# A graph-attention kernel: the first head pair's weights are split in two halves, and TensorE awaits them half by half

## The diff under test

For the first pair alone, ScalarE and VectorE handle the parts of feature tile 0 first, and the weights after it in two halves of three blocks of rows each (`k0=0, k1=3` and `k0=3, k1=6`). Each half counts `wph_ready` and `wpl_ready` once, so that all later pairs wait for one more. TensorE waits for the first half ahead of tile 0, and for the second ahead of block k = 3 of that tile. The loops skip the feature tile that has been handled already.

```diff
-            def pair_weights_low(i):
-                dve.wait_ge(wph_ready, i + 1)
-                nc.vector.tensor_tensor(wpl[:, :, :], wp_raw, wph[:, :, :].bitcast(F32), ALU.subtract).then_inc(wpl_ready, 1)
+            def pair_weights_low(i, k0=0, k1=KT):
+                dve.wait_ge(wph_ready, i + 2 if i else 1 + k0 // (KT // 2))
+                nc.vector.tensor_tensor(wpl[:, k0:k1, :], wp_raw[:, k0:k1, :], wph[:, k0:k1, :].bitcast(F32), ALU.subtract)\
+                    .then_inc(wpl_ready, 1)
...
-            pair_weights_low(0)
+            x1_low(0, 0)
+            pair_weights_low(0, 0, KT // 2)
+            pair_weights_low(0, KT // 2, KT)
...
-                    if i + 1 < PAIRS and n >= NT:
+                    if i + 1 < PAIRS and n >= NT and (i, n) != (-1, NT):
                         x1_low(i + 1, n - NT)
...
-                nc.scalar.activation(wph[:, :, :], wp_raw, ACT.Copy).then_inc(wph_ready, 1)
+                nc.scalar.activation(wph[:, k0:k1, :], wp_raw[:, k0:k1, :], ACT.Copy).then_inc(wph_ready, 1)
...
-            pair_weights_high(0)
+            x1_high(0, 0)
+            pair_weights_high(0, 0, KT // 2)
+            pair_weights_high(0, KT // 2, KT)
...
-                        x1_high(i + 1, n - NT)
+                        if (i, n) != (-1, NT):
+                            x1_high(i + 1, n - NT)
...
                 if t == 0:
-                    pe.wait_ge(wpl_ready, i + 1)
+                    pe.wait_ge(wpl_ready, i + 2 if i else 1)
...
                 for k in range(KT):
+                    if i == 0 and t == 0 and k == KT // 2:
+                        pe.wait_ge(wpl_ready, 2)
```

More of the change, by code:

```diff
@@ L1478, in out_high, with pair_weights_high @@
                     .then_inc(t_high, 1)
-            def pair_weights_high(i):
+            def pair_weights_high(i, k0=0, k1=KT):
                 if i:
```

## The computation

```python
x1 = jax.nn.relu(x @ W_ah + b_ah)
xs = [jax.nn.relu(gat_conv(x1, src, dst, W, a_s, a_d, b)) for W, a_s, a_d, b in (...3 layers...)]
# in gat_conv
h = (x @ W).reshape(N, H, C)
e = jax.nn.leaky_relu(as_n[src] + ad_n[dst], NEG_SLOPE)
p = jnp.exp(e - m[dst])
out = segment_sum(alpha[:, :, None] * h[src], dst, num_segments=N)
```

## The kernel as it stood

| | |
|---|---|
| median of three timed runs | 1460.84 us (1460.37 to 1461.86) |
| profiled execution, its own time | 1459.77 us |
| its span, first to last instruction | 1457.2 us |
| TensorE busy | 94% of the span |
| VectorE busy | 73% |
| ScalarE busy | 34% |
| mean granted TensorE clock | 0.979 |

### Profiler output for the unedited kernel

How to read it: one execution, slowest core, us unless ns; L and a number is a source line. 1 busy time by engine, 2 the same in 40 slices (tenths; PEclk the granted TensorE clock), 3 DMA queues, 4 the chain that set the end, 5 groups by cost and what they waited for, 6 DMA issues and landing times.

```text
span 1457.2 us, 21232 instructions
## 1 busy us (share of the span) xinstructions
PE 1369.5 (94%) x8204; PEld 1285.9 (88%) x8204; DVE 1063.7 (73%) x1966; ACT 490.2 (34%) x813; POOL 36.5 (3%) x41
## 2 busy tenths in 40 slices
PE   4999899899999789799999999999999999999886
PEld 4965566899999789799999999999999999999875
DVE  6867988599999741477777677767767766778666
ACT  3310122234334420443432433243334324323363
POOL 2100000000000013000000000000000000000000
PEclk9999999999999889899999999999999999999998
DMA  8410000122221274710110120111011011104003
GB/s 231 153 66 0 2 1 1 68 69 86 86 86 54 66 227 126 225 68 1 36 38 14 56 74 1 68 36 39 1 68 47 28 48 44 54 1 136 4 0 106
DMA packets 23428, 91.58 MB, mean 63 GB/s; under 512 B 3549, under 2 KB 4672, under 8 KB 20397
## 3 DMA queue, kind: packets, MB, share of 16 engines
q1 hardware_dynamic: 22417, 88.06, 18.8%
q10 hardware_dynamic: 924, 2.30, 0.6%
HBM read 79.29 MB, written 11.06 MB: 62 GB/s over the span
## 4 chain that ended last, share of the span: by engine, by line
PE 51%; DVE 6%; ACT 2%; issue 0%; DVEq 0%
PE psum L1623 25%; PE psum L101 8%; PE psum L102 8%; PE psum L103 8%; DVE hN L1263 1%; PE psum L1637 1%; DVE prob L1247 1%; PE psum L1677 1%; DVE prob L1241 1%; DVE acc L1372 0%; PE psum L1662 0%; DVE x1l L1270 0%; ACT xn L1504 0%; DVE wpl L1289 0%; ACT prob L1458 0%
## 5 line engine op out<-in xcount | busy, mean ns | idle before, releaser
L1623 PE MATMUL psum<-hN,prob 125*125 125x193 f32 x2400 | 409.0, 327 | 1.5 <-DVE hN L1263 1.5
L1623 PEld LDWEIGHTS psum<-hN,prob 125*125 125x125 f32 x2400 | 395.4, 187 | 2.0 <-issue 1.8
L1458 ACT ACTIVATE prob<-prob,acol 125x1250 f32<-125x1250 f32 x120 | 160.9, 1341 | 381.5 <-DVE prob L1241 381.5
L1247 DVE SCALAR_TENSOR_TENSOR prob<-prob,cnt 125x1250 f32<-125x1250 f32 x120 | 174.7, 1456 | 56.3 <-ACT prob L1458 56.3
L1241 DVE SCALAR_TENSOR_TENSOR prob<-vrow,ncol,urow 125x1250 f32<-125x1250 f32 x120 | 182.0, 1516 | 9.5 <-PE psum L1623 9.5
L704 DVE CUSTOM_DVE_ANT_0 junk<-mask,arow 125x1250 bf16<-125x1250 uint8 x120 | 174.8, 1457 | 3.1
L101 PE MATMUL psum<-woh,xlh 128*125 128x384 f32 x360 | 127.4, 354 | 2.6 <-DVE acc L1285 2.6
L101 PE MATMUL psum<-wph,x1h 128*125 128x384 f32 x330 | 118.9, 360 | 10.5 <-DVE x1l L1270 9.2
L596 PE MATMUL psum<-hot_src,hot_dst 125*125 125x416 bf16 (+1 forms) x588 | 115.8, 352 | 8.1 <-DVE hot_src L426 8.1
L102 PE MATMUL psum<-wol,xlh 128*125 128x384 f32 x360 | 122.9, 341 | 0.0
L103 PE MATMUL psum<-woh,xll 128*125 128x384 f32 x360 | 122.2, 340 | 0.0
(11 more groups left out here) (219 smaller groups left out, 2223.1 us busy)
## 6 DMA issues: line engine op xcount, KB each, us to landing
arow<-scratch_a SPq DMA_DIRECT2D x12, 625.0 KB, 4.0
urow<-scratch_uv SPq DMA_DIRECT2D x12, 625.0 KB, 4.2
vrow<-scratch_uv SPq DMA_DIRECT2D x12, 625.0 KB, 6.3
wq_raw<-in_w_qkv SPq DMA_DIRECT2D x6, 1152.0 KB, 6.8
wp_raw<-in_w_pair SPq DMA_DIRECT2D x6, 1152.0 KB, 7.8
wo_raw<-in_w_out SPq DMA_DIRECT2D x6, 1152.0 KB, 5.7
wl<-in_w_gat SPq DMA_DIRECT2D x4, 1152.0 KB, 7.2
xN<-in_x SPq DMA_DIRECT2D x10, 336.0 KB
```

Source lines behind the costliest of these rows:

```text
L1247: nc.vector.scalar_tensor_tensor(prob[n % RING][:, :], prob[n % RING][:, :], 1.0, cnt[:, n % NT, :], op0=ALU.min, op1=ALU.mult).then_inc(p ...
L1458: nc.scalar.activation(prob[n % RING][:, :], prob[n % RING][:, :], ACT.Exp, bias=acol[:, n // NT, n % NT:n % NT + 1]).then_inc(e_ready, 1)
L1623: last = nc.tensor.matmul(bank(t // 2)[0:P, 193 * (t % 2):193 * (t % 2) + 193], ring[:, t * P:(t + 1) * P], hN[i % 2][:, j, 193 * s:193 * ...
```

## Measured

New time over old: 0.9982, so close to no change.

Over 22 runs each, the changed kernel has a median of 1458.67 us (1457.49 to 1460.75) and the kernel before 1461.06 us (1459.47 to 1463.55). The ratio is 0.9982, 95% interval 0.9976 to 0.9988: 1.8 to 3.5 us faster, by the medians 2.4. That is clear of noise and just under the 0.2% that I had set as what can be told.

The account below looks back on a forecast made before the run. The prediction took TensorE, busy for 94% of the span, to bound the kernel. The 2.30 us earlier start, with waits costing nothing and the clock term zero, gave 1460.84 - 2.30 = 1458.5 us, range 1456.0 to 1460.6.

Parts of the forecast that it names:

- The start: At the section's start, TensorE's first weight load comes at 586.86 instead of 589.16, 2.30 us earlier (bounds 2.1 to 2.5).
- The waits that take over: After the new start, second weight half, `x1l_odd` and DRAM rows could be late next; all were forecast in time.
- The second half: Second half of `wpl`, ready at 588.13, ahead of tile 0's fourth block: 1.6 us to spare, 0.3 at worst.
- The feature tile behind it: `x1l_odd`, queued behind the halves on VectorE: ready at 588.87, wanted at 592.8, or 590.0 at full clock.
- the rows from DRAM: First head's `vrow` lands at 591.5, VectorE first reads it at 600.55; 2.3 us earlier leaves over 6 us.
- TensorE's own readiness: In another block TensorE's first matmul stood 1.15 us behind another engine's first instruction; here it has 3.4 us.
- Rival 3: DRAM rows, second half or TensorE's readiness hold the section, and the time stays at 1460.8; chance 0.06.
- The carry: From 589.2 to 627 TensorE paces or releases all, so the 2.3 us gained at 587 are there at 627.
- The clock: Tile 0's slow stretch after the start stays 5.9 us, term zero; with 4.9 us, 0.45 us more gained.
- Rival 1: The clock rises at 595.1 whenever TensorE starts, 8.2 us run slow instead of 5.9: 1459.6; chance 0.12.
- Rival 2: The shorter pause doesn't lower the clock; tile 0 runs at full clock, 2.6 us more gained: 1455.9; chance 0.08.
- Rival 4: From 1409 to 1457, the shift turns another stretch slow, costing 2.7 us if as long as tile 0's: 1461.2; chance 0.05.

Follow-up runs that it names:

- six pieces: The changed kernel with the first pair's weights in six pieces instead of two halves and a wait ahead of each block of tile 0; 1457.70 us.
- the later start: The kernel before with three more copies on ScalarE ahead of `wph`; 1463.81 us, ratio 1.0017.
- the order alone: The changed kernel with feature tile 0 first but the weights whole behind it and one wait; ratio 0.9997 to the kernel before.
- the halves alone: The changed kernel with the weight halves first and feature tile 0 behind both, second wait kept; ratio 0.9991 to the kernel before.
- one wait: The changed kernel with TensorE waiting for both weight halves ahead of tile 0; 1459.51 us, ratio 0.9989 to the kernel before.
- the fill: Unread matmuls in TensorE's pause at the section's start: four on the changed kernel, 1456.42 us; seven on the kernel before, 1459.57 us.
- six pieces and the fill: The changed kernel with the first pair's weights in six pieces and three unread matmuls in TensorE's pause; 1455.56 us, ratio 0.9959.

## Review

### Why the prediction came out as it did

**The start.** Forecast at 2.30 us, measured 2.42. The sizes were right (first half of `wph` over at 1.90 us, forecast 1.88; the two halves of `wpl` 2.63 us, forecast 2.62). The 0.12 us are in the hand-overs: I had taken 0.11 us for each, and the chain shows 0.02 and 0.04, while each first half took 0.02 us more than forecast.

**The waits that take over.** The second half was in time, as forecast; its wait costs nothing that the trace shows, and putting it ahead of the tile costs 1.27 us. The feature tile behind it was in time too, and so were the rows from DRAM. VectorE's timeline has its first `prob` right behind its forerunner, where the earlier trace rows stood before:

```profile
596.06 0.94 DVE L1270 TENSOR_TENSOR x1l_odd<-x1T,x1h_odd 128x750 fp32r<-128x750 f32 x1 [2.21 <-ACT x1h_odd L1469]
596.92 1.51 DVE L1241 SCALAR_TENSOR_TENSOR prob<-vrow,ncol,urow 125x1250 f32<-125x1250 f32 x1
```

TensorE's own readiness held nothing back either: with six pieces it loads 2.40 us behind ScalarE's first instruction. Rival 3 is out.

**The carry.** One to one to the aggregation in all ten profiles, with a start shifted by 3.4 us to the one side and 3.2 to the other. To the end of the kernel the mean spans agree with it within their intervals of 0.5 to 1.2 us: against the kernel before, the later start is 3.1 us longer (its load 3.15 later), the order alone 0.2 shorter (0.26 earlier), the halves alone 1.0 (0.89), one wait 1.2 (1.15), the changed kernel 1.95 (2.42), six pieces 2.9 (3.35).

**The clock.** I had set this term at zero, and named 4.9 and 5.9 us as the lengths that the trace showed. In this profile it was 4.2, which brings 0.8 us, and seven profiles without a fill gave 4.0 to 6.0. So the term was not zero in this pair, and leaving it out was the step of the prediction that missed. The lengths don't follow the start (5.9 us at a load of 5.75, 4.0 at 4.86, 5.3 at 2.40), so I take it as a draw; that one kernel draws differently from run to run isn't shown at this place, as there is one trace of each. Rival 1, the rise at a fixed time, is refuted in its simple form: counted from the section's start the clock rises at 11.7 us before, at 7.5 in the changed kernel and at 7.7 with six pieces, and the stretch after the load never reached the 8.2 us that it would need. What it rests on is borne out: the order alone and the halves alone, with loads 0.6 us apart, rose at 10.4 and 8.9 us behind the section's start. That the place of the rise is no fixed distance from the start of the work agrees with the Trainium skill, "TensorE: Matmul & The Clock Gate", section "What's actually happening", by which the monitor is free-running and the point of the rise varies with where the matmuls happen to begin. The 500 ns either way that the section gives for this are less than the seven profiles show, 4.0 to 6.0 us; the measurement decides.

**The other rivals.** Rival 2, no fall in the shorter pause, did not come by itself: the clock was low from 583.66 on, about 2.6 us behind the last matmul. Its price of 2.6 us was about right for the reason given: with the clock kept up by the fill, the aggregation comes 2.68 us earlier on the kernel before and 1.90 on the changed one, whose slow stretch was the shorter. By the medians it is 1.7 and 2.2 us. Rival 4, a further slow stretch late in the kernel, did come in this profile, though near 1360 and not behind 1409 where I had looked for it: 3.4 us long, by the rate of tile 0 worth 3.4 x 0.455 = 1.5 us and 1.6 as measured, too little to turn the sign.

**The number.** The median came out at 1458.67 against 1458.5 forecast. That the start moved as forecast and carried over is shown; that the medians meet so closely is in part luck. The 2.4 us between them are 1.9 us of span and 0.5 us outside it, a term that the forecast didn't have, and 1.9 us are less than the 2.42 of the start, though their interval takes it in. The forecast started from a median of three runs, 1460.84, and 22 runs gave 1461.06.

### What to carry to other kernels

Write down what stands in one line ahead of the engine that bounds the kernel. Splitting an operand pays in full only together with an order in which the first piece is the last thing that is waited for: here the parts alone gave 0.3 and 0.9 us, together 2.4. A wait in the middle of an accumulation that was met in time cost nothing here, with one such wait or with five, so it can be tried as fine as the producers allow. And when a pause of a few microseconds comes before dense work on TensorE, its price is the pause and the slow stretch behind it; a few unread matmuls in the pause bought about as much as the reordering did (2.2 and 1.7 us against 2.4). And compare the spans as well as the times: here a fifth of the gain lay outside the span.

### What the runs showed that I had not expected

- The slow stretch after a pause differed between profiles of nearly the same program: 4.0, 4.2, 4.9, 5.3, 5.3, 5.9 and 6.0 us from the first weight load. With 0.455 us lost for each, this one place moves the time by 0.9 us, about a quarter of the spread between runs (3.3 to 4.1 us over 22 runs).
- The clock also fell where the pause was short and partly filled. With six pieces and the fill, TensorE had stood still for 1.9 us and worked for 1.1 when the clock fell; with the same pause and a fill of four on the changed kernel, and with seven on the one before, it stayed at 1.00 throughout. Whether the fill would hold in every execution isn't shown: there is one trace of each.
- Cutting an operation costs little, as neighbours on an engine overlap: six pieces of `wpl` take 2.90 us, two 2.63, one 2.56.
- Why the place of the clock's rise decides on the stretch near 1360, in five of ten profiles, is left open.
- The time outside the span fell by 0.5 us with the change, though the change stands far from the first and the last instruction. The cause is open.
